# Attention split into 6 and 10 batches, row sums placed in their own batches, first loads in another order

## The edit

The first part gets 6 batches and the second 10. In the second part a batch of its own is summed into `part`, in SBUF, and goes straight to `out`; it is no longer stored to `part_d` and fetched again. The 24 tiles of the first part are divided over the ten batches, two or three to each, in the batch's first half (`c == 0`); the batch's own four tiles are summed in its second half (`c == 1`). The tokens are loaded second; the constants that the first products need follow, then the keys, then the other weights under a semaphore of their own. The first stack is cleared at once, the second after the second rotation.

```diff
-BH = B // 2
+PARTS = (6, 10)
-NCONST = 14
+NCONST = 8
+NLATER = 5
...
+        BH, b0 = PARTS[half], sum(PARTS[:half])
...
+        before = [TB * PARTS[0] * g // PARTS[1] for g in range(PARTS[1] + 1)]
+        for g in range(PARTS[1]):
+            summed += [(t, False) for t in range(before[g], before[g + 1])] + [(TB * (PARTS[0] + g) + q, True) for q in range(TB)]
+            ends.append(len(summed))
+        res_v = part_v if half == 0 else out[b0:b0 + BH].rearrange("b (t p) n -> b p t n", p=P)
...
-            sp.wait_ge(s_zr, 2)
-            sp.dma_start(zrow_d, qst[1][80:82].bitcast(F32)).then_inc(s_zd, 16)
-            sp.wait_ge(s_zd, 16)
+            sp.dma_start(identf[:], A.ident).then_inc(s_c, 16)
             tokens_in(0)
+            sp.dma_start(th[64:82, :], A.krows).then_inc(s_kr, 16)
+            for dst, src in loads:      # masks, wq, cos, sin, hmask, force, edge
+                sp.dma_start(dst, src).then_inc(s_c, 16)
             keys_in(0, 0, 0)
+            for dst, src in later:      # wv, wsg, wsu, wo, wsd
+                sp.dma_start(dst[:], by_k(src)).then_inc(s_c2, 16)
+            sp.wait_ge(s_zr, 1)
+            sp.dma_start(zrow_d, qst[0][80:82].bitcast(F32)).then_inc(s_zd, 16)
             keys_in(0, 1, 1)
             split_out(0, 0)
+            sp.wait_ge(s_zd, 16)
             queries_in(0, 0)
             selection_in(0, 0, 0)
             split_out(1, 1)
+            sp.wait_ge(s_zr, 2)
             queries_in(1, 1)
...
             def gather(n):
...
                 if u > 0:
-                    pool.wait_ge(s_ob[r], 16 * u)
+                    if summed[n - RG][1]:
+                        pool.wait_ge(s_ad, n - RG + 1)
+                    else:
+                        pool.wait_ge(s_ob[r], 16 * stored[n])
-                if j is not None:
-                    pool.wait_ge(s_ps, 16 * j + 16)
-                pool.dma_start(total[:, r, :], part_t[t]).then_inc(s_tl[r], 16)
+                if not own:
+                    pool.dma_start(total[:, r, :], part_t[t]).then_inc(s_tl[r], 16)
...
-            dve.wait_ge(s_c, 16 * NCONST)
-            for c in range(2):
+            def clear_stack(c):
                 nc.vector.memset(qst[c][64:P].bitcast(F32), 0.0)
                 nc.vector.memset(kst[c][64:P].bitcast(F32), 0.0).then_inc(s_zr, 1)
...
+            clear_stack(0)
+            dve.wait_ge(s_c, 16 * NCONST)
             nc.vector.tensor_copy(cb[:].rearrange("p i n -> p (i n)"), r1[:]).then_inc(s_cv, 1)
...
-                    if i in (5, 15) and half == 1 and (b > 0 or c == 0):
-                        add_rows()
+                    if i in (5, 15) and half == 1 and (c == 1 or i // 10 < before[b + 1] - before[b]):
+                        add_rows(b)
...
             def output(b, v):
                 dve.wait_ge(s_xr, 16 * b + 16)
+                if half == 1:
+                    dve.wait_ge(s_ad, ends[b])
...
+                if own:
+                    target = part[:, t % TB, :]
+                    dve.wait_ge(s_xr, 16 * b + 16)
+                else:
+                    target = total[:, r, :]
+                    dve.wait_ge(s_tl[r], 16 * stored[n] + 16)
...
             selection(0, 0)
             rotate(0, 1)
+            clear_stack(1)
...
-            if half == 1:
-                for q in range(TB):
-                    add_rows()
```

More of the change, by code:

```diff
@@ L742, in attention @@
         sem = lambda n: K.semaphore(ctx, nc, f"{n}_h{half}")
-        b0, rows = BH * half, slice(BH * half * S, BH * (half + 1) * S)
+        BH, b0 = PARTS[half], sum(PARTS[:half])
+        rows = slice(b0 * S, (b0 + BH) * S)
         ks_d = ks_all[b0:b0 + BH]
@@ L804, in attention @@
         s_c = sem("a_consts_loaded")
+        s_c2 = sem("a_later_consts_loaded")
+        s_kr = sem("key_rows_loaded")
         s_cv = sem("a_consts_ready")
@@ L821, in attention @@
         s_zd = sem("zero_rows_stored")
+        s_kz = sem("key_rows_spread")
         s_kb = sem("k1_spread")
@@ L867, in attention @@
         out_t = out.rearrange("b (t p) n -> (b t) p n", p=P)
[L868 to L871, removed]
+        summed = []
+        before = [TB * PARTS[0] * g // PARTS[1] for g in range(PARTS[1] + 1)]
+        ends = []
+        for g in range(PARTS[1]):
+            summed += [(t, False) for t in range(before[g], before[g + 1])] + [(TB * (PARTS[0] + g) + q, True) for q in range(TB)]
+            ends.append(len(summed))
+        stored = [sum(1 for k in range(r, n, RG) if not summed[k][1]) for n in range(NT + 1) for r in [n % RG]]
+        res_v = part_v if half == 0 else out[b0:b0 + BH].rearrange("b (t p) n -> b p t n", p=P)
         block = ctx.enter_context(nc.Block())
@@ L881, in _ @@
         def _(sp):
[L882 to L888, removed]
+            by_k = lambda src: src.rearrange("(k p) n -> p k n", p=P)
+            loads = [(r1[:].rearrange("p (i n) -> p i n", i=4), A.masks), (wq[:], by_k(A.WqT)), (cos[:], A.cos), (sin[:], A.sin),
+                     (hmask[:], A.hmask), (force[:], A.force), (edge[:], A.edge)]
+            later = [(wv, A.WvT), (wsg, A.sgT), (wsu, A.suT), (wo, A.WoT), (wsd, A.sdT)]
+            assert len(loads) + 1 == NCONST and len(later) == NLATER
             def tokens_in(b):
@@ L900, in part_out @@
                 sp.wait_ge(s_bF, bb.count("y1", b))
-                sp.dma_start(part_v[bass.ds(b, 1)].rearrange("o p t n -> p (o t) n"), part[:]).then_inc(s_ps, 16)
+                sp.dma_start(res_v[bass.ds(b, 1)].rearrange("o p t n -> p (o t) n"), part[:]).then_inc(s_ps, 16)
             def split_out(u, c):
@@ L1012, in gather @@
             def gather(n):
-                t, j = summed[n]
+                t, own = summed[n]
                 r, u = n % RG, n // RG
                 if u > 0:
-                    pool.wait_ge(s_ob[r], 16 * u)
+                    if summed[n - RG][1]:
+                        pool.wait_ge(s_ad, n - RG + 1)
+                    else:
+                        pool.wait_ge(s_ob[r], 16 * stored[n])
+                    pool.sem_inc(s_pass_s, 1)
                 nc.gpsimd.tensor_copy(gidx[:, r, :], K.slots[:, t, :]).then_inc(s_gi, 1)
-                if j is not None:
-                    pool.wait_ge(s_ps, 16 * j + 16)
-                pool.dma_start(total[:, r, :], part_t[t]).then_inc(s_tl[r], 16)
+                if not own:
+                    pool.dma_start(total[:, r, :], part_t[t]).then_inc(s_tl[r], 16)
                 pool.wait_ge(s_gi, n + 1)
@@ L1026, in store @@
             def store(n):
-                pool.wait_ge(s_ad, n + 1)
-                pool.dma_start(out_t[summed[n][0]], total[:, n % RG, :]).then_inc(s_ob[n % RG], 16)
+                if not summed[n][1]:
+                    pool.wait_ge(s_ad, n + 1)
+                    pool.dma_start(out_t[summed[n][0]], total[:, n % RG, :]).then_inc(s_ob[n % RG], 16)
             def combine_all():
@@ L1037, in combine_all @@
                 for r in range(RG):
-                    pool.wait_ge(s_ob[r], 16 * len(range(r, NT, RG)))
+                    pool.wait_ge(s_ob[r], 16 * sum(1 for k in range(r, NT, RG) if not summed[k][1]))
             if half == 0:
@@ L1047, in _ @@
             pe.wait_ge(s_c, 16 * NCONST)
-            pe.wait_ge(s_cv, 1)
             def fill(name, b):
@@ L1106, in attend @@
                 beside(-1)
+                if isinstance(u, int) and u < 2:
+                    pe.wait_ge(s_kz, HU * (c + 1))
                 pe.wait_ge(s_st[c], 144 * b + 144)
@@ L1250, in _ @@
             queries(0, 1)
+            pe.wait_ge(s_cv, 1)
+            pe.wait_ge(s_c2, 16 * NLATER)
             sequence(0, True, False)
@@ L1284, in gate @@
             def gate(b, i):
+                if isinstance(b, int) and b == 0 and i == 0:
+                    act.wait_ge(s_kz, 2 * HU)
                 o, _ = filled(f"G{i}", b)
@@ L1388, in _ @@
                 dve.wait_ge(s_zr, c + 1)
+                dve.wait_ge(s_kr, 16)
                 for h in range(HU):
-                    nc.vector.tensor_copy(kst[c][64:82, h, :], th[64:82, :])
+                    nc.vector.tensor_copy(kst[c][64:82, h, :], th[64:82, :]).then_inc(s_kz, 1)
             nc.vector.memset(vsb[:, :, :, HD:HD + 1], 1.0)
             nc.vector.memset(vsb[:, :, :, HD + 1:32], 0.0)
+            clear_stack(0)
+            dve.wait_ge(s_c, 16 * NCONST)
             nc.vector.tensor_copy(cb[:].rearrange("p i n -> p (i n)"), r1[:]).then_inc(s_cv, 1)
@@ L1527, in attend @@
                 for g in range(2):
-                    if half == 1 and (b > 0 or c == 0):
-                        add_rows()
+                    if half == 1 and (c == 1 or 2 + g < before[b + 1] - before[b]):
+                        add_rows(b)
                     dve.wait_ge(s_bR, bb.count(f"o{g}_{c}", b))
@@ L1544, in _, with add_rows @@
             done = [0]
-            def add_rows():
+            def add_rows(b):
                 n = done[0]
                 done[0] += 1
```

(9 more changed lines are left out.)

## The computation

```python
x = L0_attn_x                                   # (16, 512, 256)
xn = _layernorm(x, axis=-1)
# attention: q, k rotated; k1 = block keys (32 tokens each); the 8 best blocks of each query,
# and the last 128 keys, are attended to, softmax, times v, times W_o
# ffn: top 6 of 32 experts for each token, weights tw:
#   routed = sum over chosen experts of tw * (silu(g) * u @ dn.T)
#   shared = (silu(xf @ sg.T) * (xf @ su.T)) @ sd.T
x = x + attention(xn) + routed + shared
```

## The kernel as it stood

| | |
|---|---|
| time, median of 3 | 3117.84 us (3105.41 to 3121.31) |
| profiled execution: its own time, its span | 3116.99 us, 3115.3 us |
| busy, share of the span | PE 76%, DVE 57%, POOL 37%, ACT 31% |
| mean granted TensorE clock | 0.865 |
| constants asked for, first part | 410.56 us |
| constants asked for, second part | 2058.89 us |
| last tile store issued | 3109.4 us |

### One profiled run, no edit

One profiled execution on the slowest core, in us unless ns is written; L12 is line 12 of the kernel. 1 busy time (PEld: TensorE's weight loads), 2 busy tenths in 40 slices (PEclk: granted clock), 3 DMA queues, 4 the chain that ended last, 5 costly groups with the idle time before them and its releaser, 6 DMA issues. The chain is left out here.

```text
span 3115.3 us, 52004 instructions
## 1 busy us (share of the span) xinstructions
PE 2355.8 (76%) x15937; PEld 1776.5 (57%) x15938; DVE 1760.7 (57%) x5929; ACT 968.1 (31%) x2190; POOL 1157.7 (37%) x1448
## 2 busy tenths in 40 slices
PE   2677617787877887849999999946878778778781
PEld 1445504555555655528999999934545545545551
DVE  5666655655555556514553333337676776676772
ACT  1111104343343433412333333313334334334330
POOL 0000056666666400004443333332155454454463
PEclk9677658889889988979999999977989889888886
DMA  4122257656666653345555555556557656656632
GB/s 138 61 82 81 88 137 177 180 148 164 179 152 165 145 75 55 59 172 184 169 171 169 169 171 169 171 141 122 103 123 151 133 127 144 134 128 143 125 113 64
DMA packets 281375, 419.41 MB, mean 135 GB/s; under 512 B 38586, under 2 KB 198211, under 8 KB 280428
## 3 DMA queue, kind: packets, MB, share of 16 engines
q1 hardware_dynamic: 177358, 222.98, 31.7%
q0 software_dynamic: 46896, 128.00, 14.3%
q10 hardware_dynamic: 57010, 67.19, 6.1%
HBM read 242.59 MB, written 176.62 MB: 135 GB/s over the span
## 5 line engine op out<-in xcount | busy, mean ns | idle before, releaser
L648 POOL COPY wtile<-w_gate_up 128x512 f32 x416 | 256.2, 645 | 728.1 <-PE psG L616 385.5
L1517 DVE TENSOR_REDUCE m_h<-psS_h 128x1 f32<-128x512 f32 (+2 forms) x768 | 351.5, 503 | 262.0 <-PE psS_h L1133 261.0
L1152 PE MATMUL psS_h<-qst_h,kst_h 128*128 128x512 f32 (+3 forms) x1024 | 396.7, 446 | 107.0 <-DMA qst_h<-mT_h 95.4
L1128 PE MATMUL psS_h<-kst_h,qst_h 128*128 128x512 f32 (+3 forms) x1024 | 397.8, 437 | 79.0 <-DVE m_h L1517 64.7
L989 POOL DMA_INDIRECT xs_d<-xns_h,idx_h x384 | 380.7, 991 | 206.3 <-issue 112.2
L1023 POOL DMA_INDIRECT yk_h<-y_d,gidx_h x384 | 381.4, 993 | 122.5 <-issue 122.5
L616 PE MATMUL psG<-xT,wtile 128*128 128x128 f32 x3328 | 407.5, 276 | 0.0
L616 PEld LDWEIGHTS psG<-xT,wtile 128*128 128x128 f32 x3328 | 389.7, 193 | 0.5 <-DVE xT L684 0.4
L1330 ACT ACTIVATE p0T_h<-psS_h 128x512 f32<-128x512 f32 x256 | 145.4, 600 | 699.6 <-PE psS_h L1157 696.5
L1152 PEld LDWEIGHTS psS_h<-qst_h,kst_h 128*128 128x128 f32 x1024 | 219.7, 218 | 126.0 <-DMA qst_h<-mT_h 66.6
L1128 PEld LDWEIGHTS psS_h<-kst_h,qst_h 128*128 128x128 f32 x1024 | 208.4, 205 | 110.2 <-DVE m_h L1517 61.3
(11 more groups left out here) (177 smaller groups left out, 3976.7 us busy)
## 6 DMA issues: line engine op xcount, KB each, us to landing
xrow<-xs_d SPq DMA_DIRECT2D x208, 256.0 KB, 2.6
y_d<-yrow ACTq DMA_DIRECT2D x208, 256.0 KB, 2.1
kst_h<-k_split SPq DMA_DIRECT2D x128, 256.0 KB
qst_h<-q_split SPq DMA_DIRECT2D x128, 256.0 KB
k_split<-ksp SPq DMA_DIRECT2D x64, 256.0 KB, 2.6
q_split<-split_h SPq DMA_DIRECT2D x64, 256.0 KB, 2.3
xin<-in_x SPq DMA_DIRECT2D x16, 512.0 KB, 6.2
xn_d<-xnorm SPq DMA_DIRECT2D x16, 512.0 KB, 4.1
```

The source lines that it names most:

```text
L648: nc.gpsimd.tensor_copy(wtile[:, j, i], w_all[:, :, bass.ds(cols["v"][2 * j + i], 2 * I)]).then_inc(s_wt[i], 1)
L1128: nc.tensor.matmul(psS[:, j, at:at + n], qst[c][:, h, P * t:P * t + P], kst[c][:, h, 0:n], start=True, stop=False)
L1152: nc.tensor.matmul(psS[:, j, at:at + n], kst[c][:, h, P * t:P * t + P], qst[c][:, h, P * t:S], start=True, stop=False)
L1517: ins = nc.vector.tensor_reduce(m[:, heads[0], t:t + 1], psS[:, j, at:at + n], AX.X, ALU.max)
```

## On the chip

Change in run time: -2.5%.

The changed kernel takes 3038.19 us (median of 4, 3032.56 to 3044.04), the kernel before 3116.93 us in the runs beside it: 0.9753 of it, 95% interval 0.9718 to 0.9788, about 79 us less. The profiled execution took 3042.77 us, its span is 3041.1 us, the mean granted clock 0.872.

The account below looks back on a forecast made before the run. Both attention parts were taken as bound by the chain of PE scores, DVE maxima and ACT exponentials, no engine full. 3118 + 6 (loops) - 50 (end) - 44 (starts) = 3030 us, range 3003 to 3060.

Parts of the forecast that it names:

- The end: After the last batch: four tiles gathered, summed and stored at 11 us each leave the path; the batch store ends the work, -50 us.
- The starts: At each part's start: PE begins 30 us sooner, 8 us given back, so twice 22, -44 us.
- gave back 8 us a part: At each part's start: estimated loss to second stack's clearing before first maxima and queries queued behind keys and later weights.
- The loops: In both parts' batch loops: the sum stays, except four row sums that leave the tail and enter the loop, +6 us.
- A row sum therefore costs the loop only about 1 to 1.4 us: Second part's loop: eight row sums explain 115 to 117 us a batch against about 108 in the first part.
- The way to slower: Second part: bunched own rows expose one 11 us gather tile in each of ten batches, +110 us, 3140 us; slower 0.02.

## Review

### Why the prediction came out near: 3030 us forecast, 3038 us measured

The main cause of the measured gain is two pieces of idle path that the change takes away, and each was run alone. Ending with a batch's own store instead of four more tiles takes 53.9 us off the end (57.9 to 4.0 us after the last addition); the kernel with only the parts and the sums changed is 42 us faster, ratio 0.9865. The new order of loads and clearing lets PE start 11.3 instead of 41.1 us after a part's first load and brings the first addition of a batch 28.8 and 13.1 us earlier; the kernel with only that changed is 38 us faster, ratio 0.9878.

**The end: forecast -50 us, measured -53.9.** The forecast kept 3.8 us after the last landing as the program's end. They did not stay: in the changed kernel the span ends 3.3 us after the issue of the last store, and stores of this kind land 3.2 us after their issue (median in the loop); before the change the span ended 5.9 us after the last issue.

**The starts: forecast -44 us, measured -41.9 with the sums changed, -45.9 with the start alone.** PE's first work came 29.8 us sooner in the second part, forecast 30. The forecast gave back 8 us a part, for the clearing of the second stack and for queries that queue behind keys and weights. The size is about right: from first load to the first maxima the gain was 21.8 and 19.8 us, so 8 and 10 us were given back. But the two causes don't share it as named. In the first part PE's first scores came 24.6 us sooner, of the 29.7 gained at its start, and then VectorE's first maxima came 3.8 us after the scores instead of 1.0: the second clearing, which ended only then, cost 2.8 us. In the second part it cost nothing: it was over at 1873.3 us, the scores came at 1875.0, and VectorE's maxima waited for them. There the whole 10 us were lost ahead of the scores, most of it where the stored queries were read back 16.4 us after their store's issue instead of 7.5, while the DMA engines were full of keys and later weights; the issue of the second keys alone stretched to 10.6 us.

What was not named: the second part's first batch now has six row sums instead of four. Its first addition came 170.5 us after the first load with the new start alone and 178.2 us with both halves of the change. The products do lengthen this first batch (with five of six left out it took 166.7 us), but the 7.7 us are no price of two sums: with eight sums in it, in the kernel with equal parts, it took 175.1 us. The same stretch of the first part, which has no sums, moved between 162.3 and 167.1 us among the kernels with the new start.

**The loops: forecast +6 us, measured +9.7. Here a step failed**: "A row sum therefore costs the loop only about 1 to 1.4 us", with the sum of both parts staying the same as sums are spread thinner. (A row sum adds up the six expert rows of 128 tokens, six products on VectorE.) Spreading 64 sums over ten batches instead of eight bought nothing: a batch takes 117.7 us with 6.4 sums and 117.6 with eight. With five of the six products taken away from VectorE it still takes 117.3 us, while PE's wait for the maxima rows, 8 KB pieces that SyncE sends into an operand stack, grows from 5.1 to 11.7 us a batch. With one gather for six, and all products, it takes 112.7 us and that wait is under 1 us. So of the 8.7 us that a batch of the second part costs above one of the first, 5.0 to 5.6 go with the gathers (their traffic, or GpSimd's work for them: both were left out together) and at most 1 with the products; about 3 stay open. The difference of 109 and 118 us between the parts was read rightly, and put down to the wrong one of two things that come together.

That the forecast of this term came near is luck. By 8.7 us a batch, moving two batches costs 17 us, and the kernel with equal parts and all else changed shows it: its loops take 1561.7 us, those of the changed kernel 1579.0, 17.3 more. The changed loops took only 9.7 us more than those before because the equal-parts loops are themselves 7.6 us shorter than those before (1569.3), of which up to 6 us can be the difference between two traces. That kernel took 3025.15 us in another series of runs: the 6 to 10 split itself gained nothing.

The Trainium skill, page "DMA: Bandwidth & Descriptors", section "Issuing engines are not separate DMA queues", says that transfers started by the scalar, sync or gpsimd engine end up on the same 16 DMA engines and interleave. The trace agrees as far as it goes: PE's wait for a small transfer of SyncE falls when GpSimd gathers one row for six, from 5.1 to under 1 us a batch with the sums kept and from 11.7 to 6.5 us with one product. With one product, SyncE's 512 KB result store, for whose landing it waits before it sends that small transfer, lands after 7.5 us beside six gathers a tile and after 3.5 us beside one (medians; with the sums kept 3.2 and 3.0). The gathers only add to the wait, as it is 5.0 us a batch in the first part, where nothing is gathered.

**The rest, +11.1 us in the front stage.** No line of that stage differs. Windows of the front stage, 50 to 340 us, before and after:

```profile
50.00:340.00 290.00, 200.10 (x889) 137.90 (x888) 182.23 (x703) 54.30 (x96) 0.00 (x0) 0.76 0.21 74
```

```profile
50.00:340.00 290.00, 207.54 (x882) 139.99 (x881) 174.24 (x688) 52.69 (x94) 0.00 (x0) 0.72 0.19 69
```

PE is busy 7 us longer on fewer instructions, at a granted clock of 0.72 for 0.76 (PE has gaps there all along, and moves between 1.2 and 2.4 GHz). The front stage ended between 409.3 and 410.6 us in the kernel before and in those with half of the change, and between 415.6 and 421.7 us in the five that have both halves. Whether that is chance or comes with the program's layout stays open. The forecast had no term for it. Without these 11 us the profile would show -85 us, against a forecast of -88; with them it shows -74, and the medians of the runs -79. The end gave 4 us more than forecast, the starts 2 less, the loops cost 4 more, and part of the nearness of the total is that the first of these offsets the others.

**The way to slower** that the forecast named, VectorE waiting in each batch for one tile of gathers, 110 us in all, did not happen: the steps are no longer than before, and no wait of VectorE in the second part is put down to the gathers. GpSimd is the one that waits, for VectorE to free its buffers (409.5 us in the second part's loop).

### What to carry to other kernels

Look first for path that belongs to no loop: a tail of fetch, sum and store behind the last batch, and constants that the first product doesn't need ahead of the tokens. Together they were 96 us of 3117 here, and their saving could be estimated from the timeline to within a tenth. When two parts of a kernel differ in cost a batch, don't put it on the engine that looks busier: gathers and arithmetic that come together have to be taken away one at a time, and when removing one changes nothing, look which wait has grown in its place.

### What the runs showed of the hardware

- Removing five sixths of the products that VectorE adds (its busy time in 800 us fell from 548 to 447 us) left the batch at 117.3 us: the wait for two 8 KB transfers grew from 5.1 to 11.7 us a batch.
- Removing five of six gathers took the DMA share from 0.54 to 0.45 and 5.0 us off a batch, at equal VectorE work; PE's granted clock over the stretch rose from 0.87 to 0.90.
- With no gathers beside it that wait was already 5.0 us a batch: it came from what SyncE had issued, or waited for, before these transfers.
- With one product, SyncE's 512 KB result store landed 7.5 us after its issue beside six gathers a tile, and after 3.5 us beside one (medians).
- The same front stage took 409 to 422 us, with the granted clock over it between 0.76 and 0.72.
